# A new order of three engines' work inside each head of a fused attention and mixture-of-experts kernel

**Trace summary.** One profiled execution on the slowest core, in us unless ns is written; L12 is line 12 of the kernel. 1 busy time (PEld: TensorE's weight loads), 2 busy tenths in 40 slices (PEclk: granted clock), 3 DMA queues, 4 the chain that ended last, 5 costly groups with the idle time before them and its releaser, 6 DMA issues.

```text
span 630.9 us, 16914 instructions
## 1 busy us (share of the span) xinstructions
PE 559.0 (89%) x4584; PEld 385.3 (61%) x4584; DVE 489.6 (78%) x1098; ACT 444.4 (70%) x1021; POOL 263.1 (42%) x632
## 2 busy tenths in 40 slices
PE   1599559688999999999999999999999999999984
PEld 1594227455666666666666666666666666666763
DVE  5997964578778878887887788778878887887456
ACT  2322564268788878888888788888878888888670
POOL 7630000325444355445544554454355445544303
PEclk9959869799999999999999999999999999999997
DMA  8992255533335334434443353335334434532247
GB/s 251 178 241 80 101 175 200 162 88 61 97 86 116 90 95 104 104 92 103 95 115 85 85 111 95 86 87 119 89 92 101 104 100 120 126 96 55 58 149 137
DMA packets 74320, 71.44 MB, mean 113 GB/s; under 512 B 12786, under 2 KB 64692, under 8 KB 74164
## 3 DMA queue, kind: packets, MB, share of 16 engines
q1 hardware_dynamic: 65076, 59.28, 33.0%
q0 software_dynamic: 9136, 11.80, 12.3%
q10 hardware_dynamic: 80, 0.03, 0.0%
HBM read 47.82 MB, written 23.59 MB: 113 GB/s over the span
## 4 chain that ended last, share of the span: by engine, by line
PE 53%; ACT 16%; issue 11%; DVE 10%; DMA 6%; SPq 3%; ACTq 1%; DVEq 0%; POOLq 0%; POOL 0%
ACT PSB L1073 9%; PE PSB L908 7%; PE PSB L776 6%; PE PSB L802 6%; ACT PB L1082 6%; PE PSB L900 5%; PE PSB L824 5%; PE PSB L821 4%; PE PSB L879 4%; PE PSB L798 3%; PE PSB L772 2%; PE PSB L677 2%; DVE WDS L1288 2%; PE PSB L861 2%; DMA XN<-in_L_attn_qkv_dram 1%
## 5 line engine op out<-in xcount | busy, mean ns | idle before, releaser
L1353 DVE TENSOR_REDUCE NEGM<-PSB 128x1 f32<-128x1024 f32 (+7 forms) x256 | 192.3, 751 | 56.9 <-PE PSB L776 54.7
L1073 ACT ACTIVATE PSB<-PSB,NEGM 128x1024 f32<-128x1024 f32 (+7 forms) x256 | 182.5, 713 | 38.7 <-DVE NEGM L1353 38.5
L1082 ACT ACTIVATE PB<-PSB 128x128 f32<-128x128 f32 (+7 forms) x256 | 166.3, 651 | 32.3 <-PE PSB L802 30.7
L1359 DVE TENSOR_SCALAR PB<-PB 128x128 f32<-128x128 f32 (+7 forms) x256 | 117.3, 468 | 26.7 <-ACT PB L1082 24.4
L776 PE MATMUL PSB<-STACKS 111*128 111x512 bf16 (+3 forms) x384 | 105.5, 330 | 0.0
L802 PE MATMUL PSB<-STACKS 111*128 111x512 bf16 (+3 forms) x384 | 104.1, 326 | 0.0
L798 PE MATMUL PSB<-MK,IDB 128*128 128x128 bf16 x256 | 57.2, 224 | 17.5 <-ACT PSB L1073 13.7
L1671 POOL DMA_INDIRECT moe_rows<-YE,IDX x32 | 57.9, 1809 | 29.2 <-issue 29.2
L821 PE MATMUL PSB<-PB,VH 128*32 128x256 f32 x640 | 67.7, 384 | 0.0
L772 PE MATMUL PSB<-MQ,IDB 128*128 128x128 bf16 x256 | 58.1, 227 | 1.0 <-ACT UL L1060 0.5
L824 PE MATMUL PSB<-PB,VH 128*32 128x128 f32 x1024 | 55.5, 276 | 2.4 <-DVE PB L1359 2.4
(11 more groups left out here) (200 smaller groups left out, 1163.9 us busy)
## 6 DMA issues: line engine op xcount, KB each, us to landing
WGU<-in_L_ffn_w_gate_dram SPq DMA_DIRECT2D x32, 176.0 KB
WGU<-in_L_ffn_w_up_dram SPq DMA_DIRECT2D x32, 176.0 KB
WDS<-in_L_ffn_w_down_dram SPq DMA_DIRECT2D x32, 176.0 KB
q_parts<-PB SPq DMA_DIRECT2D x8, 384.0 KB, 2.6
STACKS<-q_parts SPq DMA_DIRECT2D x32, 96.0 KB
STACKS<-k_parts SPq DMA_DIRECT2D x32, 96.0 KB
XN<-in_L_attn_qkv_dram SPq DMA_DIRECT2D x4, 512.0 KB, 5.6
moe_rows<-XN SPq DMA_DIRECT2D x1, 2048.0 KB, 9.0
```

The costliest lines, as they stand in the source:

```text
L1073: act.activation(sc, sc, ACT.Exp, bias=NEGM[:, par, i:i + 1], accum_out=LSUM[:, par, i:i + 1]).then_inc(exp1_done, 1)
L1082: act.activation(PB[:, k % 2, prob_offset(s):prob_offset(s) + (s + 1) * P], psf[:, base:base + (s + 1) * P], ACT.Exp).then_inc(exp2_done, 1)
L1353: dve.tensor_reduce(NEGM[:, par, i:i + 1], psf[:, base:base + (i + 1) * P], AX_X, ALU.max, negate=True).then_inc(max_ready, 1)
L1359: dve.tensor_scalar(p, p, FLOOR, 0.0, ALU.subtract, ALU.max).then_inc(clamp_done, 1)
```

**Timings so far.**

- time, median of 3: 633.17 us (631.96 to 634.8)
- profiled execution: 632.87 us, span 630.9 us
- PE busy: 559.0 us (89%)
- PE weight loads (PEld): 385.3 us (61%)
- DVE busy: 489.6 us (78%)
- ACT busy: 444.4 us (70%)
- POOL busy: 263.1 us (42%)
- mean granted TensorE clock: 0.963
- chain that ended last: PE 53%, ACT 16%, issue 11%, DVE 10%, DMA 6%, SPq 3%

**Computes.**

```python
xn = layernorm(x)                                    # (2, 1024, 256)
q, k, v = split(xn @ in_proj.T + in_proj_bias)       # 16 heads of 16
scores = q @ k.T * SCALE + (pos_k - pos_q) * slope   # causal mask: -inf
attn = maximum(softmax(scores), 1e-10)
s = (attn @ v) @ out_w.T + out_b

x1 = w_norm * rms_normalised(xn)
probs = softmax(x1 @ w_router);  w_topk, sel = top_k(probs, 4)
y[e] = (silu(buf[e] @ w_gate[e]) * (buf[e] @ w_up[e])) @ w_down[e]   # 32 experts, 128 rows each
out = scatter_add(y * w_topk) + sigmoid(x1 @ w_sg) * shared(x1)
result = x + s * silu(xn + out)
```

**Patch.** Each engine's loop over the eight steps `s`, in which step `s` of both passes stood side by side, is replaced by a written-out order. PE: pass-one tile 0, the expert's down product of `w - 1`, pass-two tile 0, pass-one tile 1, first values batch, and so on; both last pass-one tiles and the last parts of the expert's work stand before pass-two tile 7. ACT and DVE get orders of their own, in which `clamp` of a tile no longer comes one step behind its exponential on a fixed beat. The copy of the transposed expert rows (`turn_rows`) goes from DVE to ACT. The instructions and their shapes are otherwise the same. In the diff the removed loops are cut, since they stand in the kernel above.

```diff
--- before.py
+++ after.py
@@ -952,33 +952,61 @@
             def phase(it, k):
 
                 w = k + LEAD
...
+                ahead, here, behind = exists(it, k + 2), exists(it, k), exists(it, k - 1)
+                block, turned = exists(it, w), exists(it, w - 1)
+
+                def first(s):
+                    if ahead:
                         pass1(it, k + 2, s)
...
+
+                def second(s):
+                    if here:
+                        pass2(it, k, s, ahead)
                     if isinstance(it, int) and k == UNITS - 2 and s >= NQ - 4:
                         project(s - (NQ - 4))
                     if is_last(it, k) and s in (3, 5, 7):
                         project((s + 5) // 2)
+
+                first(0)
+                if turned:
+                    expert_down(it, w - 1, *aux_begin(it, w - 1, DN))
+                second(0)
+                first(1)
+                if behind:
+                    values(it, k - 1, 0)
+                first(2)
+                second(1)
+                if behind:
+                    values(it, k - 1, 1)
+                if block:
+                    expert_transpose(it, w, *aux_begin(it, w, TR))
+                first(3)
+                second(2)
+                if block:
+                    shared(it, w, SA, 0)
+                second(3)
+                if block:
+                    shared(it, w, SA, 1)
+                first(4)
+                second(4)
+                first(5)
+                if exists(it, k + 1):
+                    c_transpose(it, k + 1)
+                if block:
+                    expert_up(it, w, 0)
+                second(5)
+                if block:
+                    expert_up(it, w, 1)
+                if block:
+                    shared(it, w, SB, 0)
+                second(6)
+                first(6)
+                first(7)
+                if block:
+                    shared(it, w, SB, 1)
+                if block:
+                    hidden_transpose(it, w)
+                second(7)
 
             phases(pe, phase)
             project(NT // 2 - 1)
@@ -1140,26 +1168,24 @@
                     act.wait_ge(v_ready, UNITS)
                 act.activation(TANH[g], MOE[:, c], ACT.Tanh, scale=0.5).then_inc(fin_e, 1)
 
+            def turn_rows(it, k):
+
+                o = aux_task(it, k, TR)
+                act.activation(XET[:, :, :].rearrange("p c m -> p (c m)"), o[:, 0:D], ACT.Copy).then_inc(xet_ready, 1)
+
             def phase(it, k):
 
                 w = k + LEAD
...
+                ahead, here = exists(it, k + 2), exists(it, k)
+                block, turned = exists(it, w), exists(it, w - 1)
+
+                def first(s):
+                    if ahead:
                         exp1(it, k + 2, s)
+
+                def second(s):
+                    if here:
+                        exp2(it, k, s, ahead)
                     if isinstance(it, int) and k == UNITS - 2 and s >= NQ - 3:
                         projected(s - (NQ - 3))
                     if isinstance(it, int) and k == UNITS - 1 and s == 0:
@@ -1167,6 +1193,35 @@
                     if isinstance(it, int) and k == UNITS - 1:
                         for g in ((0,), (), (1,), (2,), (), (3,), (4,), (5, 6))[s]:
                             tanh_sum(g)
+
+                if turned:
+                    shared(it, w - 1, SB)
+                if exists(it, k + 1):
+                    exp_seed(it, k + 1)
+                first(0)
+                second(0)
+                if turned:
+                    weigh(it, w - 1)
+                first(1)
+                second(1)
+                first(2)
+                second(2)
+                first(3)
+                second(3)
+                if block:
+                    turn_rows(it, w)
+                if block:
+                    shared(it, w, SA)
+                second(4)
+                first(4)
+                second(5)
+                if block:
+                    tanh_gate(it, w, GU, CAP, F)
+                first(5)
+                second(6)
+                first(6)
+                first(7)
+                second(7)
 
             phases(act, phase)
             tanh_sum(NT // 2 - 1)
@@ -1358,12 +1413,6 @@
                 p = PB[:, k % 2, prob_offset(s):prob_offset(s) + (s + 1) * P]
                 dve.tensor_scalar(p, p, FLOOR, 0.0, ALU.subtract, ALU.max).then_inc(clamp_done, 1)
 
...
             def turn_shift(it, k):
 
                 dve.wait_ge(c_flipped, unit(it, k, 1, 1))
@@ -1455,40 +1504,63 @@
                 dve.wait_ge(fin_product, n + 1)
                 dve.tensor_tensor(x_late, x_late, TANH[g], ALU.add).then_inc(fin_out, 1)
 
+            def gate_up(it, k):
+
+                if k >= 1:
+                    dve.wait_ge(he_flipped, unit(it, k))
+                silu_up(it, k, GU, HN[:, :], CAP, F)
+
             def phase(it, k):
 
                 w = k + LEAD
...
+                ahead, here, behind = exists(it, k + 2), exists(it, k), exists(it, k - 1)
+                block, turned = exists(it, w), exists(it, w - 1)
+
+                def first(s):
+                    if ahead:
+                        row_max(it, k + 2, s)
+
+                def second(s):
+                    if isinstance(it, int) and k == UNITS and s == 0:
                         for g in range(2):
                             early_product(g)
...
+                    if here:
+                        clamp(it, k, s)
+                    if isinstance(it, int) and k == UNITS - 1 and s >= 2:
+                        if s == 3:
                             last_sum()
                         else:
...
+                            gate((0, 0, 1, 2, 3)[s - 2])
+
+                first(0)
+                if behind:
+                    clamp(it, k - 1, NQ - 1)
+                first(1)
+                if turned:
+                    shared(it, w - 1, SB)
+                first(2)
+                if behind:
+                    evacuate_heads(it, k - 1)
+                first(3)
+                second(0)
+                second(1)
+                second(2)
+                second(3)
+                first(4)
+                if block:
+                    shared(it, w, SA)
+                if exists(it, k + 1):
+                    turn_shift(it, k + 1)
+                first(5)
+                second(4)
+                second(5)
+                if block:
+                    gate_up(it, w)
+                first(6)
+                first(7)
+                second(6)
+                if block:
+                    hidden_turned(it, w)
 
             phases(dve, phase)
             for g in range(2, NT // 4):
```

More of the change, by code:

```diff
@@ L954, in phase @@
                 w = k + LEAD
-                for s in range(NQ):
-                    if exists(it, k + 2):
+                ahead, here, behind = exists(it, k + 2), exists(it, k), exists(it, k - 1)
+                block, turned = exists(it, w), exists(it, w - 1)
+                def first(s):
+                    if ahead:
                         pass1(it, k + 2, s)
[L958 to L977, removed]
+                def second(s):
+                    if here:
+                        pass2(it, k, s, ahead)
                     if isinstance(it, int) and k == UNITS - 2 and s >= NQ - 4:
@@ L1359, in clamp @@
                 dve.tensor_scalar(p, p, FLOOR, 0.0, ALU.subtract, ALU.max).then_inc(clamp_done, 1)
[L1361 to L1365, removed]
             def turn_shift(it, k):
@@ L1456, in add_input @@
                 dve.tensor_tensor(x_late, x_late, TANH[g], ALU.add).then_inc(fin_out, 1)
+            def gate_up(it, k):
+                if k >= 1:
+                    dve.wait_ge(he_flipped, unit(it, k))
+                silu_up(it, k, GU, HN[:, :], CAP, F)
             def phase(it, k):
                 w = k + LEAD
-                for s in range(NQ):
-                    if isinstance(it, int) and k == UNITS and s == 1:
+                ahead, here, behind = exists(it, k + 2), exists(it, k), exists(it, k - 1)
[5 more added lines that the diff above has]
+                    if isinstance(it, int) and k == UNITS and s == 0:
@@ L1463, in phase @@
                         for g in range(2):
                             early_product(g)
[L1465 to L1478, removed]
+                    if here:
+                        clamp(it, k, s)
+                    if isinstance(it, int) and k == UNITS - 1 and s >= 2:
+                        if s == 3:
                             last_sum()
                         else:
-                            gate((0, 0, 1, 2, 3)[s - 3])
```

**Forecast.** Bound: the round trip between PE and ACT through reused banks, not PE's products. Terms: 0.89 + 0.35 + 0.2 - 0.47 - 0.3 = 0.67 us a head, 21 us over 32 heads, 633 - 21 = 612 us; range 598 to 631.

**After the run.** Change in run time: -2.7%.

| | before | after |
|---|---|---|
| time, median | 632.57 us (631.61 to 634.8) | 616.12 us (612.79 to 617.26) |
| profiled span | 630.9 us | 614.7 us |

The change makes the kernel faster: the ratio is 0.9726, with a 95% interval of 0.968 to 0.9773, or 16.5 us less. The prediction was 612 us, 598 to 631.

The account below looks back on a forecast made before the run.

Parts of the forecast that it names:

- round trip between PE and ACT: In the 252 us stretch, PE and ACT waiting on each other through reused banks was read as the bound, not PE's products.
- three waits that the new order should cover: Credits a head: ACT's wait behind the first tile 0.89 us, the last exponential's 0.35, the down product's 0.2.
- two costs: Charges a head: 0.47 us of ACT for the copied turned rows, 0.3 us for fewer covers of second-pass tiles 3 to 5.
- 14.8 us a head: Time of one head, read from 17 first-pass 1024-wide exponentials in the 252 us stretch.
- 0.67: Sum of credits less charges, in us a head; 21 us over 32 heads.
- DVE's wait of 1.12 us and ACT's of 0.89 us: Between two heads, before the next first tile: both should be covered by the last 1024-wide exponential; ACT's 0.89 was credited.
- The last exponential's own wait: ACT's 0.35 us a head, covered by issuing the last second-pass product behind two first-pass tiles and two other products.
- The wait for the down product: ACT's 0.71 us a head before weighing the expert's rows, credited only in part, 0.2 us.
- The copy moved to ACT: The 256-wide copy of the turned rows leaves DVE (0.415 us) and costs ACT about 0.47 us a head.
- New waits: Second-pass tiles 3 to 5 get fewer covers, charged 0.3 us a head.
- The other side: ACT's copy lands whole, 0.5 us of new waits, only 0.7 us goes: 0.3 us more a head, about 642 us; slower 0.14.
- One part of the fear: Late in the head, the expert's down product was said to come right behind the hidden transposition; no size of its own.

**Why the prediction was right, and where its terms were off.**

The forecast of 612 us against 616.12 measured held in direction, size and range, with terms that erred both ways. It read the bound as a round trip between PE and ACT (PE's tile waits for a bank that ACT has still to read), credited three waits that the new order should cover, charged two costs, and multiplied by 32 heads.

**The bound.** The forecast said that this round trip, and not PE's products, set the pace. That was so in three heads of four. In these ("light") PE works on split products of the shared expert; the fourth ("heavy") has the shared expert's longer fp32 down product. With a third of the split products left out, 22 us of PE's work (8 products in each of 24 heads, which start about 0.117 us apart), the old kernel got only about 2 us faster (ratio 0.9938). A light head took 14.40 us with PE busy 13.58, and its chain of waits ran 8.9 us through ACT's queue. A heavy head took 16.22 us, PE busy throughout. The forecast's 14.8 us a head was the mean of the two kinds.

PE's busy time did not follow its work one for one: with 0.94 us of products left out of a light head, it fell from 13.58 to 12.88 us, 0.70 less. The Trainium skill warns of this measure (Perfetto Trace Analysis, "Identifying the Most-Contended Engine"): the busy share of matmuls is a poor sign of how close TensorE is to its limit, because pipelined instructions look smaller in the trace. The measurement here agrees that the share misleads, though not on the reason, which no run tested.

**The main cause of the gain.** PE no longer waits for ACT in the light heads. A light head went from 14.40 to 13.47 us, with PE's idle time in it falling from 0.82 to 0.09 us; a heavy one took 16.22 us before and 16.28 after, its chain all on PE in both. Over these four heads the mean is 0.68 us a head, where 0.67 was forecast. That the orders of the three engines have to fit one another is shown: the new order on PE alone gave 679.12 us, the new orders of ACT and DVE with PE's old one 735.32 us.

**From a head to the kernel.** The forecast multiplied by 32 heads. From the fifth 1024-wide reduction to the last one the gain is 17.8 us over 27 heads, 0.66 us each (174.20 to 572.70 before, 175.97 to 556.64 after); 21 of the 27 are light. The rest gives none: the new kernel's profiled execution reached its first 1024-wide reduction 3.4 us later (120.50 against 117.06), in a prologue that the change does not touch, won half of that back by the fifth, and the last 58 us are the same (58.20 and 58.06). In the profiled executions of twelve variants, with the same prologue, this first reduction fell between 117.0 and 120.6 us, so much of the 3.4 us can be the prologue's own scatter.

**The seam of two heads.** The new order puts a head's first tile close behind the previous head's last, and the last 1024-wide exponential at the very end. The forecast had DVE's wait of 1.12 us and ACT's of 0.89 us before the first tile wholly covered; both fell to 0.38. The last exponential's own wait was to give 0.35 and gave 0.07. What the forecast did not see is that the next head's first second-pass tile waits for that exponential, so a seam laid out so needs work between them. The seam alone in the old kernel gave 663.46 us, though ACT's wait before the first tile fell to 0.08 us a head; with the expert's down product moved in between, 642.41. Taking that product away from there in the new kernel gave 653.1 us, where PE's wait for an exponential (0.67 us a head) and a wait of ACT for the product itself (1.6 us) came together.

**The wait for the down product.** ACT weighs the expert's rows behind this product and waited 0.71 us a head for it; the forecast credited 0.2. In the new kernel the wait is gone. Moved early alone in the old kernel, the product took this wait away and gave nothing (637.92 us, ratio 1.0051), since ACT then waited before the two narrowest second-pass exponentials, 14.3 us over 17 heads each. Its place pays only in the new order.

**The copy moved to ACT.** The forecast charged 0.47 us a head for the copy of the turned expert rows. The copy takes 0.38 us there and costs nothing: 635.26 us (ratio 1.0019) when moved alone in the old kernel, 615.44 us (0.9717 beside 0.9726) when put back in the new one. More than half of it fills a wait that ACT had anyway, ahead of the 640-wide second-pass exponential: with the copy moved in the old kernel, this wait fell from 5.0 to 1.5 us over 17 heads.

**New waits.** The charge was 0.3 us, for second-pass tiles 3 to 5 (512 to 768 wide). Of these only the 768-wide one waits longer, by 0.18 us. The new waits stand elsewhere, 0.30 us ahead of the 896-wide second-pass exponential and 0.34 ahead of the 768-wide first-pass one. So the seam was credited too much and the copy charged too much, the down product credited and the new waits charged too little: the errors nearly cancelled, and the sum was good partly by luck.

**The other side.** The feared outcome, 642 us through waits moved rather than removed, did not come for this order, but pieces of it do just that: the down product alone gave 637.92 us, the seam alone 663.46, both together 642.41, and the new kernel with one product back at another place 650.22 or 653.1 us. One part of the fear was misread from the diff: the down product does not come right behind the hidden transposition, since the last second-pass tile and the next head's first tile stand between. Its weight load waited 0.27 us a head for its input (4.8 us over 18).

**What to carry to other kernels.**

Idle time of an engine in an in-order pipeline is not a sum of independent prices: a wait removed on one engine's queue can come back at a later instruction, as it did here wherever the engines' orders did not fit. Before multiplying a gain by the number of iterations (here heads), split them by kind; one kind may already stand at the matrix engine's own work and give nothing. Leaving out a known piece of PE's work, in both kernels, tells cheaply how much slack the engine has: in the old kernel 22 us left out gave 2, in the new one 5.6.

**What was not expected of the hardware.**

PE's order alone, with no instruction more or less, moved the time from 616 to 735 us, 19%: the new kernel with PE's old order. The 52 small products of a head that multiply probabilities with values (128x32 weights) took 2.23 us on PE when issued as 7 tiles and 1, and 2.44 us as 6 and 2; the reason was not tried, a different interleaving of their four column groups is one candidate. TensorE's granted clock was 1.00 (2.4 GHz) from 233 to 485 us in the changed order and in the slowest one alike, though PE was busy 99% in one (250.61 of 252 us) and 83% in the other (210.36).
